# A graph network's attention step reordered, with its side scatters moved

## What was changed

The side scatters between the gathers of the first attention are gone; 48 of them now follow its last gather, 14 the last gather of each of the first two gather stages, and the rest go to other entries of ASIDE. The table walk also holds the bank in which a tile is summed, so TensorE and VectorE read one word per tile in place of two. TensorE's transposes and spreads stand at other places between its sums, VectorE builds the one-hot tiles in two halves and lowers the scores straight after it found the tops, and ScalarE follows the new order.

```diff
@@ -43,11 +43,12 @@
 NEG = 1e30
 PIECES = 4
 OWN_PARTS = ((0, 2), (2, NI))
-SHARE = 2
-ASIDE = {"e0": 26, "s0p": 90, "s1p": 90, "l1x": 8, "l1f": 10, "n1": 32, "l1p": 300, "l1d": 38, "n2": 30, "l2p": 44, "l3f": 6, "l3w": 4}
+ASIDE = {"e0": 26, "s0p": 100, "s1p": 100, "l1x": 10, "l1f": 10, "n1": 32, "l1p": 304, "l1a": 48,
+         "l1d": 38, "n2": 30, "l2p": 46, "l3f": 6, "l3w": 4, "g0": 14, "g1": 14}
 BANKS = 2
 EMPTY = 64
-NEED = 256
+BANK = 256
+NEED = 512
 EPS = 1e-5
 SCAT_HALVES = ((0, 6), (6, 11))
 SG = 11
@@ -391,6 +392,11 @@
                         dve.drain()
                         nc.vector.tensor_tensor(rest[:, :], order.walk[:, :], rest[:, :], ALU.add)
                         dve.drain()
+                        nc.vector.tensor_scalar(order.walk[:, :], of, BANKS - 1, None, ALU.bitwise_and)
+                        dve.drain()
+                        nc.vector.scalar_tensor_tensor(out=rest[:, :], in0=order.walk[:, :], scalar=float(BANK), in1=rest[:, :],
+                                                       op0=ALU.mult, op1=ALU.add)
+                        dve.drain()
                         for at, need in ((0, ps_need), (T // 2, ps_need2)):
                             nc.vector.scalar_tensor_tensor(out=order.walk[:, at:at + T // 2], in0=need[:, :], scalar=float(NEED),
                                                            in1=rest[:, at:at + T // 2], op0=ALU.mult, op1=ALU.add)
@@ -533,6 +540,7 @@
 
             @block.sync
             def _(sp):
+                bring_records(sp)
                 for src, dst in load:
                     sp.dma_start(dst, src).then_inc(got, 16)
                 for q in range(PIECES if unpacked else 0):
@@ -563,6 +571,7 @@
                             pool.indirect_dma_start(
                                 out=rows[:, j, u, 0:width], out_offset=None, in_=table,
                                 in_offset=bass.IndirectOffsetOnAxis(ap=idx[:, j, u:u + 1], axis=0)).then_inc(landed[j], 16)
+                scatter(pool)
 
             @block.scalar
             def _(act):
@@ -1036,8 +1043,6 @@
 
                 def bring(k, h):
                     sp.dma_start(breaks[h][:, :], breaks_d[bass.ds(k * TH, TH), :]).then_inc(breaks_in[h], 16)
-                    if later:
-                        sp.dma_start(todo[:, h, :, :], later[0][:, bass.ds(k * SHARE + later[2], SHARE), :]).then_inc(fed[h], 16)
 
                 sp.wait_ge(ready, 1)
                 sp.dma_start(sums[:, :, :], c.zeros[:, :].rearrange("p (o c) -> p o c", o=1)
@@ -1075,21 +1076,16 @@
                         pool.indirect_dma_start(
                             out=rows[:, slot * GA + u, :], out_offset=None, in_=table,
                             in_offset=bass.IndirectOffsetOnAxis(ap=idx[:, j, u:u + 1], axis=0)).then_inc(landed[slot], 16)
-                    if later:
-                        hold(pool, fed[j % 2], turn_of(g, j, 2) * 16, held)
-                        for u in range(SHARE):
-                            pool.indirect_dma_start(
-                                out=later[1], out_offset=bass.IndirectOffsetOnAxis(ap=todo[:, j % 2, u, 4:5], axis=0),
-                                in_=todo[:, j % 2, u, 0:4], in_offset=None).then_inc(scattered[j % 2], 16)
 
                 each_group(nc.gpsimd, gather)
+                scatter(pool)
 
             @block.scalar
             def _(act):
                 act.wait_ge(ready, 1)
 
                 def copy_hot(k, h, from_h):
-                    act.wait_ge(hot_made, k + 1)
+                    act.wait_ge(hot_made, k * 2 + 2)
                     act.wait_ge(delivered, k + 1)
                     nc.scalar.copy(hotb[h][:, :, :], hot[from_h][:, :, :]).then_inc(hotb_made, 1)
 
@@ -1114,7 +1110,7 @@
                 def empty(k, u0, n):
                     what = walk_of(nc, mybir.EngineType.Activation, order, k * GA + u0, n)
                     for u in range(n):
-                        bank = flat(part[:, bass.ds(within((what[u] // EMPTY) % (NEED // EMPTY), BANKS), 1), 0:cols])
+                        bank = flat(part[:, bass.ds(within((what[u] // EMPTY) % (BANK // EMPTY), BANKS), 1), 0:cols])
                         row = flat(sums[:, bass.ds(within(what[u] % EMPTY, NB), 1), 0:cols])
                         act.wait_ge(summed, k * GA + (ring * GA + u0 + u + 1))
                         nc.scalar.copy(row, bank)
@@ -1138,15 +1134,15 @@
                     empty(k, 0, 4)
                     if comes(k + 2):
                         copy_hot(k + 2, j % 2, (j + 2) % 3)
-                    empty(k, 4, 6)
+                    empty(k, 4, 2)
                     if comes(k + 2):
                         repeat_follows(k + 2, j % 2)
                     if comes(k + 1):
                         fade(k + 1)
-                    empty(k, 10, 2)
+                    empty(k, 6, 2)
                     if comes(k + 1):
                         weigh(k + 1, (j + 1) % ring)
-                    empty(k, 12, 4)
+                    empty(k, 8, 8)
 
                 each_group(nc.scalar, step)
 
@@ -1201,15 +1197,15 @@
                                                 top_parts[:, u, :, :].rearrange("p a h -> p (a h)"), start=True, stop=True)
                     last.then_inc(top_spread, 1)
 
-                def sum_rows(g, j, tiles, buckets, needs, u0, also=None):
+                def sum_rows(g, j, tiles, walk, u0, also=None):
                     k, slot = g * CYCLE + j, j % ring
                     for u in tiles:
                         if u == 0:
                             pe.wait_ge(eased, k + 1)
                         if u % Q == 0:
                             pe.wait_ge(messages, k * NQ + (u // Q + 1))
-                        pe.wait_ge(emptied, (needs[u - u0] // NEED & 1023) + 1)
-                        nc.tensor.matmul(flat(part[:, bass.ds(buckets[u - u0] % BANKS, 1), 0:cols]), hot[j % 3][:, u, :],
+                        pe.wait_ge(emptied, (walk[u - u0] // NEED & 1023) + 1)
+                        nc.tensor.matmul(flat(part[:, bass.ds((walk[u - u0] // BANK) % BANKS, 1), 0:cols]), hot[j % 3][:, u, :],
                                          rows[:, slot * GA + u, :], start=False, stop=True,
                                          skip_group_check=True).then_inc(summed, 1)
                         if also:
@@ -1236,26 +1232,22 @@
                 def step(g, j):
                     k = g * CYCLE + j
 
-                    def half(u0):
-                        return (buckets_of(nc, mybir.EngineType.PE, order, k * GA + u0),
-                                walk_of(nc, mybir.EngineType.PE, order, k * GA + u0, G), u0)
-
-                    first = half(0)
                     near_one = spread_near(k + 2, j % 2, 0) if comes(k + 2) else None
-                    sum_rows(g, j, range(0, 2), *first, near_one)
+                    first = walk_of(nc, mybir.EngineType.PE, order, k * GA, G), 0
+                    sum_rows(g, j, range(0, 1), *first, near_one)
                     if comes(k + 1):
                         turn_back(k + 1)
-                    sum_rows(g, j, range(2, 4), *first, near_one)
-                    near_one = spread_near(k + 2, j % 2, G) if comes(k + 2) else None
-                    sum_rows(g, j, range(4, 6), *first, near_one)
+                    sum_rows(g, j, range(1, 3), *first, near_one)
                     if comes(k + 1):
                         deliver(k + 1, (j + 1) % 2)
-                    sum_rows(g, j, range(6, 8), *first, near_one)
-                    second = half(G)
-                    sum_rows(g, j, range(8, 11), *second)
+                    sum_rows(g, j, range(3, 4), *first, near_one)
+                    near_one = spread_near(k + 2, j % 2, G) if comes(k + 2) else None
+                    sum_rows(g, j, range(4, 7), *first, near_one)
                     if comes(k + 1):
                         spread_top(k + 1, (j + 1) % 2)
-                    sum_rows(g, j, range(11, GA), *second)
+                    sum_rows(g, j, range(7, 8), *first, near_one)
+                    second = walk_of(nc, mybir.EngineType.PE, order, k * GA + G, G), G
+                    sum_rows(g, j, range(8, GA), *second)
                     if comes(k + 2):
                         turn_scores(k + 2, j % 2)
 
@@ -1280,11 +1272,13 @@
                     nc.vector.tensor_scalar(idx[:, j, :], index[:, bass.ds(k * GA, GA)], shift, None,
                                             ALU.arith_shift_right).then_inc(staged, 1)
 
-                def make_hot(k, h):
-                    for u in range(GA if R == 1 else 0):
-                        last = nc.vector.tensor_scalar(hot[h][:, u, :], c.iota[:, :], order.local[:, bass.ds(k * GA + u, 1)], None,
-                                                       ALU.is_equal)
-                    for u0 in range(0, GA if R > 1 else 0, G):
+                def make_hot(k, h, half):
+                    u0 = half * G
+                    if R == 1:
```

(43 more changed lines are left out.)

## What the kernel has to compute

```python
# layer 1, relational attention; h_all is one projection per edge type
h_src = h_all[edge_type, src]; h_dst = h_all[edge_type, dst]
scores = leaky(einsum('ehd,hd->eh', h_src, attn_src) + einsum('ehd,hd->eh', h_dst, attn_dst))
amax = maximum(segment_max(scores, dst), 0.0)
w = exp(scores - amax[dst])
w = w / (segment_sum(w, dst) + 1e-12)[dst]
out = segment_sum(h_src * w[..., None], dst)
# layer 2, both directions: the second one needs the edges ordered by source
out = segment_sum(w * support[col], row) + segment_sum(w * support[row], col) + bias
# layer 3, attention with 2 heads
e = leaky_relu(el[src] + er[dst]); ee = exp(e - segment_max(e, dst)[dst])
out = segment_sum((ee / s[dst])[:, :, None] * h[src], dst)
```

## Where the time went without the edit

| | |
|---|---|
| median of 3 runs | 9301.92 us |
| profiled execution, its own time | 9305.23 us |
| its span | 9303.5 us |
| TensorE matmul busy | 4702.2 us (51%) |
| VectorE busy | 4089.5 us (44%) |
| ScalarE busy | 1835.7 us (20%) |
| GpSimd busy | 6350.7 us (68%) |
| gathers of the first attention (L1075, l1a) | 825.6 us busy, 832 of them, mean 992 ns |
| gathers of the second attention (L1075, l3a) | 800.9 us busy, 832 of them, mean 963 ns |

### One profiled run, no edit

The page is one execution under the profiler, slowest core; times in us unless marked ns, Lnnn a source line. Parts: engine busy times, 40 slices in busy tenths (PEclk is TensorE's granted clock), DMA queues, the critical chain, the costliest instruction groups (busy, mean ns, idle before and its releaser), DMA issues. The chain is left out here.

```text
span 9303.5 us, 124679 instructions
## 1 busy us (share of the span) xinstructions
PE 4702.2 (51%) x20884; PEld 3548.9 (38%) x20885; DVE 4089.5 (44%) x13679; ACT 1835.7 (20%) x5176; POOL 6350.7 (68%) x6566
## 2 busy tenths in 40 slices
PE   0000055654755656885565553555555565355554
PEld 0000044443644445434444432444444444244453
DVE  7785055554311114326666654222222221555554
ACT  0000000000100001215555552000000000355553
POOL 2777777776677775767666656777767777277771
PEclk9999987776877777997777776777777777655555
DMA  1001045555333343344333332333343334333333
GB/s 50 2 2 38 2 151 156 156 156 132 118 105 104 105 102 77 117 159 114 107 107 109 107 83 72 105 104 105 105 93 105 105 105 100 105 80 79 79 79 69
DMA packets 446907, 894.64 MB, mean 96 GB/s; under 512 B 148278, under 2 KB 265268, under 8 KB 439732
## 3 DMA queue, kind: packets, MB, share of 16 engines
q0 software_dynamic: 276352, 607.67, 25.6%
q1 hardware_dynamic: 170164, 282.83, 9.1%
HBM read 767.69 MB, written 108.83 MB: 94 GB/s over the span
## 5 line engine op out<-in xcount | busy, mean ns | idle before, releaser
L563 POOL DMA_INDIRECT g_rows<-h,g_idx x1664 | 1594.1, 958 | 547.2 <-issue 505.6
L621 PE MATMUL g_part<-g_rows,g_hot 128*128 128x257 f32 (+1 forms) x3328 | 1216.8, 544 | 867.5 <-DMA g_rows<-h,g_idx 860.8
L621 PEld LDWEIGHTS g_part<-g_rows,g_hot 128*128 128x128 f32 x3328 | 927.9, 286 | 1124.4 <-issue 918.2
L1075 POOL DMA_INDIRECT k_x<-l_rows,l1a_idx x832 | 825.6, 992 | 389.2 <-issue 221.7
L1075 POOL DMA_INDIRECT k_x<-l_rows,l3a_idx x832 | 800.9, 963 | 405.3 <-issue 231.6
L216 POOL DMA_INDIRECT rec_dst<-so_rec_ring,so_addr_ring x781 | 773.7, 991 | 385.6 <-issue 240.0
L563 POOL DMA_INDIRECT l2r_rows<-support,l2r_idx x832 | 788.7, 948 | 279.6 <-issue 252.8
L563 POOL DMA_INDIRECT l2d_rows<-support,l2d_idx x832 | 789.3, 949 | 260.9 <-issue 253.1
L1212 PE MATMUL l1a_part<-k_x,l1a_hot 128*128 128x264 f32 x1664 | 657.0, 519 | 545.6 <-DVEq L1408 393.1
L621 PE MATMUL l2d_part<-l2d_rows,l2d_hot 128*128 128x256 f32 x1664 | 617.6, 551 | 446.7 <-DMA l2d_rows<-support,l2d_idx 441.0
L621 PE MATMUL l2r_part<-l2r_rows,l2r_hot 128*128 128x256 f32 x1664 | 610.1, 546 | 451.3 <-DMA l2r_rows<-support,l2r_idx 448.5
(11 more groups left out here) (424 smaller groups left out, 8458.5 us busy)
## 6 DMA issues: line engine op xcount, KB each, us to landing
g_keyrow<-edge_keys SPq DMA_DIRECT2D x104, 512.0 KB, 4.1
l_rows<-l1p_out SPq DMA_DIRECT2D x49, 1056.0 KB
g_rows<-h,g_idx POOLq DMA_INDIRECT x1664, 2.8
l1a_local_row<-edge_locals SPq DMA_DIRECT2D x52, 512.0 KB
l3a_local_row<-edge_locals SPq DMA_DIRECT2D x52, 512.0 KB
k_x<-l_rows,l1a_idx POOLq DMA_INDIRECT x832
l2d_rows<-support,l2d_idx POOLq DMA_INDIRECT x832, 2.7
l2r_rows<-support,l2r_idx POOLq DMA_INDIRECT x832, 2.7
```

Source lines behind the costliest of these rows:

```text
L563: pool.indirect_dma_start(out=rows[:, j, u, 0:width], out_offset=None, in_=table, in_offset=bass.IndirectOffsetOnAxis(ap=idx[:, j, u:u + 1 ...
L621: nc.tensor.matmul(flat(part[:, bass.ds(buckets[u] % RUNS, 1), 0:cols]), hot[:, j, u, :], rows[:, j, u, 0:cols], start=False, stop=True, s ...
L1075: pool.indirect_dma_start(out=rows[:, slot * GA + u, :], out_offset=None, in_=table, in_offset=bass.IndirectOffsetOnAxis(ap=idx[:, j, u:u ...
```

## Measured

Run time went down by 0.66%.

The kernel after takes 9240.69 us (median of 4 runs, 9240.53 to 9242.27) beside 9302.93 us of the kernel before in the same comparison: ratio 0.9934, 95% interval 0.9921 to 0.9947. It is faster by 62 us; 172 us were forecast, and 9240.69 lies above the range, which ended at 9215.

What follows compares the result with a forecast made beforehand. The prediction took VectorE and TensorE waiting for each other to close the first attention's loop, with GpSimd not its only bound. 9302 - 192 for its steps + 17 for moved scatters gave 9127; predicted 9130 us, range 9050 to 9215.

Steps and rivals of the forecast that it cites:

- No engine's own floor forbids 22.3 us a step: First attention: VectorE needs 17.4 us a step, nearly 20 with drains, and GpSimd 20 without two scatters, so 22.3 is possible.
- The term of 3.7 us saved a step: First attention: each of 52 steps gets 3.7 us shorter, from 26 us to 22.3 us.
- VectorE's new wait for the spread of the tops: First attention: lowering now follows the tops at once and waits 1 to 2 us for their spread.
- the second attention runs at GpSimd's pace and gains nothing: Second attention: 199 gathers in 250 us are already GpSimd's pace; no gain but a few us in its tail.
- VectorE and TensorE waiting for each other: First attention's loop: TensorE waits 7.3 us a step for VectorE's easing, VectorE 3.2 us for the delivered run tops.
- not as idle as assumed: Scatters added outside the first attention and the first two gather stages: the few added elsewhere lie in idle time.
- The rival named for the slower side: Both attentions: lowering stands 5 us for its spread, second at 22 us a step, first at 26, 9400 us; slower 0.04.
- 192 forecast for the first attention: First attention: 52 steps times 3.7 us, 192 us saved.
- 17 for the scatters: Moved scatters: 0 to 5 us behind the first attention's last gather, some 6 us behind each of two gather stages.

## Afterwards

### Why the prediction was wrong

The direction was right and so was the source, but the time came out 111 us above the forecast of 9130 us. The change made the kernel 62 us faster. The main cause is the new order of the engines in the first attention: it removed VectorE's wait of 3.2 us a step for the delivered run tops and with it TensorE's 7.3 us a step for VectorE, so that the stage went from 1349.5 to 1244.0 us. With the scatters put back between the gathers but the new order kept it still took 1250.6 us; with the scatters moved and the old order kept, 1347.9 us; with two table words per tile back, 1243.3 us.

- The forecast took 3.7 us off each step, from 26 to 22.3 us, with the words "No engine's own floor forbids 22.3 us a step". That is the step that failed: it priced VectorE and GpSimd, and not ScalarE. ScalarE empties a bank per tile for 1.28 us, 20.5 us a step, and with the cast, the exponentials and its table reads it is full at 24 us. With its last eight table words read behind the one-hot cast, the stage fell from 1244.0 to 1223.5 us and the kernel's ratio to before from 0.9934 to 0.9887. Its busy share, 58% of a window before the change (143.83 us of 250), hid this: the gaps of 0.45 us behind its pairs of copies, in which the drains stand, are not counted as busy.
- The term of 3.7 us saved a step measured 2.0. Whether 22.3 us is in reach of the other engines stays open, since in every run on the new order most steps are as long as ScalarE's own stream, with each of its intervals at its usual length. From 4500 to 5300 us it is 24.3 us; with the reads early 23.8, with the cast cut to one tile of 16 (which leaves out the other 15) 23.9, and with both together 23.9 again, because ten words read behind the short cast hold the next copy back for 1.94 us, as long as behind the long one. VectorE's new wait for the spread of the tops was allowed 1 to 2 us and is 2.65, but it lies on an engine that is not the bound. When the lowering was moved back behind the scores, in the kernel with both reliefs, the stage took 1258.4 us in place of 1228.3: ScalarE then waited some 0.5 us a step longer for the lowered scores.
- That the second attention runs at GpSimd's pace and gains nothing failed too. Its gathers did run at that pace, but the emptying ran behind them: 1069.1 us before the change against gathers of 1053.3 us, and 1082.1 us after. The one-hot cast used to hide a read of six table words and now hides two, and behind the exponentials eight are read in place of four: 0.93 us from the second exponential to the next copy in place of 0.69. The difference of 0.24 us in 52 steps is 12.5 us, about the 13 us that the change lost there. With the eight read behind the cast, the stage took 1051.2 us.
- The forecast took VectorE and TensorE waiting for each other, and not GpSimd with its scatters, for what closes the loop of the first attention. This held: with the scatters moved alone the kernel got 0.3% slower, 9329.24 against 9299.51 us. But their new places cost 29 us, not 17: 20.7 us ahead of the first attention and 8.5 us behind its last emptying. The two gather stages and the two projections behind them were not as idle as assumed (first staging copy of the first projection 2.7 us later, of the second 14.0, of the attention's tables 19.4).
- The rival named for the slower side, a lowering that stands 5 us for its spread, named a wait that is there, but at too large a size, 2.65 us a step in the first attention and 0.5 us in the second (18.4 us in 750), and it is not shown to cost anything: ScalarE, not VectorE, sets the step of both.

In sum: 192 forecast for the first attention, 105.5 measured; nothing for the second, 13.0 lost; 17 for the scatters, 29 measured.

### What to carry to other kernels

When several engines meet in every step, price each engine's step from its timeline, from one instruction to the same one a step later, drains and reads included, and not from its busy share; a new order can give back no more than the way down to the next of these. Transfers taken off an engine that is waiting for others bring nothing, and putting them into seeming gaps elsewhere can cost. Table reads are free behind a long instruction and not between short ones, so count where each read stands when an order is changed. And before a run with two reliefs is read as more relief, look at the interval that they were to shorten: here the second one gave back what the first had hidden.

### What the runs showed of the hardware

- A read of eight table words into ScalarE's registers stood open for about 0.63 us (0.85 against 0.22 us from the exponential to the next copy); behind a cast of 1.90 us it cost about 0.1 us.
- Cutting that cast from 2048 to 128 columns shortened it from 1.90 to 0.30 us, but the next copy came only 0.5 us sooner, 1.27 us after the cast's start in place of 1.80, with two words read in between. With ten words read there it came 1.94 us after the start, behind the short cast and behind the long one alike.
- GpSimd's indirect scatters between gathers take up its waiting time almost without slowing the stage: with two of them a step its wait for free slots was 26.7 us in 900 and the stage took 1250.6 us, without them 138.5 us and 1244.0 us.
